# A graph attention kernel: gather indices sent by SyncE, and the weighing of values in two halves

## What was changed

SyncE sends the index columns of the next batch by a DMA from SBUF to SBUF in place of GpSimd's copy, ahead of its third load of q rows, after it has waited for all gathers of the batch before; GpSimd waits for that DMA. VectorE's `weigh` becomes two instructions of two tiles each; the first stands ahead of the sums of the scores (in the second quad of a batch behind them and `maxima_4`), the second where the whole one stood.

```diff
+        idx_in = [sem(f"idx_in_{r}") for r in range(2)]
...
+                def next_indices(old, new):
+                    if old is not None:
+                        for i in range(QB):
+                            sp.wait_ge(kv_in[old.r][i], (old.use + 1) * (16 * J))
+                    sp.dma_start(idxb[:, new.r, :], srcV[:, ds(new.B * T, T)]).then_inc(idx_in[new.r], 16)
+
                 def body(quad, batch):
-                    an = batch(0)
+                    an, old, new = batch(0), batch(-1), batch(1)
                     if an is None:
+                        if new is not None:
+                            next_indices(None, new)
                         return
                     steps = [Step(quad(i), h) for i in range(QB) for h in range(2)]
                     for i, x in enumerate(steps):
+                        if i == 2 and new is not None:
+                            next_indices(old, new)
                         b = block_of(sp, x)
...
                         pool.wait_ge(s["v_used"], x.n + 1)
                         if i == 0:
-                            held(pool)
-                            pool.tensor_copy(idxb[:, an.r, :], srcV[:, ds(x.t, T)]).then_inc(s["idx_done"], 1)
-                            pool.wait_ge(s["idx_done"], an.g + 1)
+                            pool.wait_ge(idx_in[an.r], (an.use + 1) * 16)
                         held(pool)
...
-                def weigh(x):
+                def weigh(x, half):
                     if x is None:
                         return
-                    dve.wait_ge(s["g_used"], x.n * 2 - 2 + 2 * RQ)
-                    dve.tensor_tensor(W[:, x.half, :, :, 0:HD], split(kv[:, x.r, x.tiles, D:2 * D]),
-                                      PP[:, x.r, x.tiles, :, 0].unsqueeze(3).to_broadcast([P, J, HEADS, HD]), ALU.mult
-                                      ).then_inc(s["v_used"], 1)
+                    if half == 0:
+                        dve.wait_ge(s["g_used"], x.n * 2 - 2 + 2 * RQ)
+                    two = slice(2 * half, 2 * half + 2)
+                    tiles = slice(x.i * J + 2 * half, x.i * J + 2 * half + 2)
+                    last = dve.tensor_tensor(W[:, x.half, two, :, 0:HD], split(kv[:, x.r, tiles, D:2 * D]),
+                                             PP[:, x.r, tiles, :, 0].unsqueeze(3).to_broadcast([P, 2, HEADS, HD]),
+                                             ALU.mult)
+                    if half == 1:
+                        last.then_inc(s["v_used"], 1)
...
                         edge_term(quad(i))
+                        if i != 1:
+                            weigh(quad(i - LQ), 0)
                         reduce_scores(quad(i))
                         if i == 1:
                             maxima_4(batch(-1))
-                        weigh(quad(i - LQ))
+                            weigh(quad(i - LQ), 0)
+                        weigh(quad(i - LQ), 1)
```

## The computation

```python
q = (x @ Wq + bq).reshape(n, heads, d)      # heads = 8, d = 32; k and v likewise
e = (edge_attr @ We).reshape(-1, heads, d)
kj = k[src] + e
vj = v[src] + e
alpha = einsum('ehd,ehd->eh', q[dst], kj) / sqrt(d)
m = segment_max(alpha, dst)
ex = exp(alpha - m[dst])
denom = segment_sum(ex, dst)
out = segment_sum((ex / (denom[dst] + EPS))[:, :, None] * vj, dst)
# then a gated skip: beta * xr + (1 - beta) * out
```

## The kernel as it stood

| what | value |
|---|---|
| time, median of 3 runs | 5731.09 us (5729.99 to 5733.08) |
| the profiled execution's own time | 5733.96 us |
| its span in the profile | 5732.0 us |
| busy: TensorE (PE) | 4695.1 us, 82% |
| busy: VectorE (DVE) | 4035.9 us, 70% |
| busy: GpSimd (POOL) | 3213.7 us, 56% |
| busy: ScalarE (ACT) | 2555.1 us, 45% |
| share of GpSimd's gathers (line 869) in the chain that ended last | 37% |

### Profiler output for the unedited kernel

One profiled execution on the slowest core, in us unless ns is written; L12 is line 12 of the kernel. 1 busy time (PEld: TensorE's weight loads), 2 busy tenths in 40 slices (PEclk: granted clock), 3 DMA queues, 4 the chain that ended last, 5 costly groups with the idle time before them and its releaser, 6 DMA issues.

```text
span 5732.0 us, 109329 instructions
## 1 busy us (share of the span) xinstructions
PE 4695.1 (82%) x21799; PEld 3488.3 (61%) x21800; DVE 4035.9 (70%) x7800; ACT 2555.1 (45%) x6983; POOL 3213.7 (56%) x3264
## 2 busy tenths in 40 slices
PE   5979999988879799988999788899899983229990
PEld 3467777777744677777777446777677762217660
DVE  4568888777878688788888787788787878800008
ACT  0155655555610565565555115555565653302210
POOL 2167777777711777777777117777777761140004
PEclk9999999999989899999999899999999995559995
DMA  5477777777733777777777338777777763321214
GB/s 156 146 227 231 231 230 228 230 227 229 227 115 133 233 229 229 229 232 231 230 228 218 116 131 244 229 228 232 229 229 229 231 201 110 113 92 60 90 50 132
DMA packets 555951, 1091.15 MB, mean 190 GB/s; under 512 B 92317, under 2 KB 353869, under 8 KB 555872
## 3 DMA queue, kind: packets, MB, share of 16 engines
q0 software_dynamic: 246976, 814.13, 47.3%
q1 hardware_dynamic: 301696, 269.65, 15.7%
q10 hardware_dynamic: 7200, 6.56, 0.3%
HBM read 969.02 MB, written 122.43 MB: 190 GB/s over the span
## 4 chain that ended last, share of the span: by engine, by line
POOL 39%; issue 26%; PE 16%; DVE 13%; DMA 3%; POOLq 1%; DVEq 1%; ACT 1%; SPq 0%; ACTq 0%
POOL s_ring L869 37%; PE psQ L1047 4%; PE psQ L608 4%; PE psT L622 2%; PE psA L622 2%; DMA s_ring<-kv_dram,s_idxb 2%; PE psA L1131 2%; PE psQ L1075 1%; DVE s_ring L1371 1%; DVE s_ring L1372 1%; DVE s_W L1334 1%; DVE s_zr L1335 1%; DVE s_W L1331 1%; DVE s_W L1330 1%; DVE s_W L1329 1%
## 5 line engine op out<-in xcount | busy, mean ns | idle before, releaser
L869 POOL DMA_INDIRECT s_ring<-kv_dram,s_idxb x2640 | 2872.6, 1088 | 902.4 <-issue 768.1
L1075 PE MATMUL psQ<-s_qring,s_OH 128*128 128x264 f32 x5280 | 1508.0, 412 | 163.0 <-DVE s_prod L1422 143.4
L1131 PE MATMUL psA<-s_W,s_G 128*128 128x272 f32 x5280 | 1509.7, 412 | 96.8 <-DVE psA L1506 92.2
L1416 DVE TENSOR_TENSOR s_prod<-psQ,s_ring 128x1024 f32<-128x1024 f32 x660 | 806.8, 1222 | 687.7 <-DMA s_ring<-kv_dram,s_idxb 490.0
L1075 PEld LDWEIGHTS psQ<-s_qring,s_OH 128*128 128x128 f32 x5280 | 963.2, 197 | 337.6 <-issue 189.7
L1131 PEld LDWEIGHTS psA<-s_W,s_G 128*128 128x128 f32 x5280 | 917.6, 194 | 243.8 <-issue 135.9
L916 ACT ACTIVATE s_G<-s_iota_r,s_ndl 128x128 f32<-128x128 f32 x2640 | 882.3, 392 | 12.9 <-PE psA L1055 10.7
L1431 DVE TENSOR_REDUCE s_alpha<-s_prod 128x32 f32<-128x1056 f32 x660 | 827.1, 1253 | 23.8 <-DVE s_prod L1422 0.3
L969 ACT ACTIVATE s_acc<-psA x1320 | 517.7, 392 | 726.2 <-PE psA L1118 703.6
L1495 DVE TENSOR_TENSOR s_W<-s_ring,s_PP 128x1024 f32<-128x1024 f32 x660 | 806.5, 1222 | 36.9 <-PE psA L1131 15.0
L931 ACT ACTIVATE s_OH<-psG 128x512 f32<-128x512 f32 x660 | 394.0, 597 | 611.1 <-PE psG L1064 609.5
(11 more groups left out here) (235 smaller groups left out, 4477.7 us busy)
## 6 DMA issues: line engine op xcount, KB each, us to landing
s_qring<-qx_dram SPq DMA_DIRECT2D x1320, 132.0 KB
s_ring<-kv_dram,s_idxb POOLq DMA_INDIRECT x2640
qx_dram<-s_ring POOLq DMA_DIRECT2D x75, 521.0 KB, 4.3
kv_dram<-s_ring POOLq DMA_DIRECT2D x75, 512.0 KB, 3.2
s_G<-qx_dram SPq DMA_DIRECT2D x75, 257.0 KB, 2.8
s_res<-res_dram SPq DMA_DIRECT2D x165, 64.5 KB
slots_dram<-s_prod POOLq DMA_DIRECT2D x16, 512.0 KB, 9.6
s_ring<-in_w SPq DMA_DIRECT2D x16, 512.0 KB, 4.6
```

Of the source, the lines that this page charges most:

```text
L869: pool.indirect_dma_start(kv[:, an.r, t, :], None, kv_dram, bass.IndirectOffsetOnAxis(ap=idxb[:, an.r, t:t + 1], axis=0)).then_inc(kv_in[a ...
L1075: last = pe.matmul(psQ[:, j, 0:QW], OH[:, j, :], qring[:, 2 * x.i + h, :], start=True, stop=True)
L1131: last = pe.matmul(here, G[:, q.r, q.i * J + j, :], W[:, q.half, j, :, :].rearrange("p h w -> p (h w)"), start=False, stop=True, skip_grou ...
L1416: dve.tensor_tensor(prod[:, :, :, 0:HD], split(psQ[:, :, 0:D]), split(kv[:, x.r, x.tiles, 0:D]), ALU.mult).then_inc(s["k_used"], 1)
```

## A guess before measuring

GpSimd's gathers were taken to bound the edge stage. Savings of 119 us (index copy) and 132 us (halves) summed to 251, less 20 given back, some 230, giving 5500 us, between 5425 and 5610.

## On the chip

The edit saved 3.1% of the run time.

| | before | after |
|---|---|---|
| median, us | 5732.09 (4 runs, 5729.99 to 5740.94) | 5557.37 (4 runs, 5542.15 to 5562.01) |
| the profiled execution's own time, us | 5733.96 | 5542.15 |
| span of the profile, us | 5732.0 | 5540.4 |
| gathers of the edge stages, busy, us | 2872.6 | 2769.6 |
| idle ahead of them, us | 902.4 | 871.3 |

The ratio is 0.9688, 95% interval 0.9666 to 0.9709: 175 us faster, where some 230 were forecast. The profiled execution after is the fastest of its four, so the two profiled executions are 192 us apart. In these, the edge stages took 198 us less: the gathers 103 us, and what stands between them 95. The rest of the program took 7 us more.

The account below looks back on a forecast made before the run.

Parts of the forecast that it names:

- GpSimd sets the pace: In the edge stage GpSimd never waits for a free buffer; a batch of 16 gathers takes it 23.1 us.
- The index copy goes: 0.72 us a batch, about 119 us: Removing GpSimd's index copy from between its gathers saves 0.72 us a batch, about 119 us over 165 batches.
- A gather that starts while VectorE weighs is drawn out: Edge-stage gathers begun during VectorE's weighing run longer: mean 1094 ns against 0.95 us, 2.3 us a batch lost.
- With pieces of half the length the wait halves at best; some gathers meet the second; 132 us: Splitting VectorE's weighing shortens the gathers' waits on GpSimd, saving 0.8 us a batch, 132 us in all.
- 20 us given back to TensorE and VectorE: Loss of 20 us: TensorE near its limit, reduced scores about 0.6 us later, four more VectorE instructions a batch.
- The way to the other side, q rows late because SyncE waits for four quads: Delayed q-row loads might make TensorE wait 3 us a batch, losing 495 us, about 5975 us; chance of slower 0.10.

## Review

### Why the prediction was right in direction and range, and too high in the gain

The main cause of the measured 175 us: GpSimd issues the gathers of the edge stages one behind the other, in the steady stretch (2200 to 3000 us of the profile after) without waiting for a buffer, so its time is the kernel's time there. From the first to the last gather of the three layers it took 3818.6 us before and 3620.2 after: 95 us less between the gathers, where the index copy had stood, and 103 us less in the gathers, which VectorE's weighing had drawn out. The rest of the program took 7 us more. That is 192 us between the two profiled executions; between the medians it is 175, and the 17 us of difference lie between executions, where no trace shows them. A gather is called held below when it begins while a piece of the weighing runs and takes over 1.0 us.

- *"GpSimd sets the pace."* Right, before and after: the idle time ahead of its gathers is put down, in the steady stretch after the change, to issue alone, and over the whole run only 3.9 us of it to a buffer that VectorE still held.
- *"The index copy goes: 0.72 us a batch, about 119 us."* Right. With only the indices moved to SyncE the kernel took 5600.5 us, 134 less: 114 us went from between the gathers, and 28 us from the gathers themselves, since they met the weighing at other places; the rest of the program gave 5 back. In the whole change only 95 us went from between the gathers. There, gaps of 0.7 to 0.8 us stood in place of 0.30 at 65 places, about once in two batches, and cost 27 us. The kernel with the indices alone has none of them; why they come with the halves is open.
- *"A gather that starts while VectorE weighs is drawn out."* Right, and shown. Before, of 621 gathers that began between 2200 and 3100 us, the 148 that began during the weighing or up to 0.05 us ahead of it took 1.55 us on average, the 120 at the score products 0.946 and the 134 at the sums 0.950. The score product reads one operand from PSUM and the sum reads one tensor; the weighing alone of the three reads two tensors from SBUF. With the weighing replaced by a reduction of one input, as long and written to the same places, gathers took 0.949 us on average and the kernel 5379 us. It is not a matter of the weighing's own data: a scan of the maxima with both tensors in SBUF drew 50 gathers out to 1.04 us on average, a scan of the same size with one of them in PSUM left 26 at 0.946. The Trainium skill, "SBUF — State Buffer", section "SBUF: two separate sides", says that VectorE and GpSimd share a pair of SBUF ports as an exclusive lock, and that a VectorE instruction with two SBUF inputs takes it against a GpSimd operation that reads SBUF; the traces agree (1.55 us against 0.946), though they show the hold and not the ports. In the other direction no hold shows: 275 products that began while a gather ran took 1.220 us on average, 22 that met no gather 1.222, so the traces bear the lock out for gathers only.
- *"With pieces of half the length the wait halves at best; some gathers meet the second; 132 us."* This is the term that was mis-sized. The gathers took 103 us less in the whole change, but 28 us less already with the indices moved and the weighing left whole; with the halves alone the kernel gained only 52 us. A gather that met one half alone lost little, 0.27 us on average where a whole weighing had cost 0.72. But not some, all gathers behind one held by a first half that stood apart met the second: 32 of 32 quads between 2200 and 2900 us, and the two gathers of such a quad lost 0.90 us together. A held gather ends 0.82 us after the first half and the next begins 0.30 us later, 1.13 us after that half's end; the second half began 1.08 us after it, because the sums of the scores, 1.25 us, stood between. Two runs showed that this spacing was the cost. With the edge term moved between the halves, so that the second began 1.33 us after the first had ended and the gather was already under way, the kernel took 5448.8 us; with both halves in a row behind the sums it took 5437.3. In neither was a gather held by the second half after one by the first, and both gave over 100 us more than the change.
- *"20 us given back to TensorE and VectorE."* No such cost shows: TensorE is busy 94% of the steady stretch after the change, but gathers wait there for nothing. TensorE became the main limit only with the gathers undisturbed, at 20.96 us a batch; the change's 21.9 stays above that.
- *The way to the other side, q rows late because SyncE waits for four quads.* It did not come about. SyncE waits 316.5 of 800 us for the gathers, and TensorE's expansion of q waits for no load.

The sum, by the two profiled executions: 95 us instead of 119 between the gathers and 103 instead of 132 in them, and 7 lost elsewhere against the 20 given back; by the medians, 175 us instead of some 230.

### What to carry to other kernels

When one engine's long instruction holds up another engine's steady stream, cutting it into pieces pays in full only with the right distance between the pieces: find the stream's period from the release of a held item (here 0.82 + 0.30 us) and see what runs at that moment. Sort the victim's instructions by what the other engine was doing when they began; one table of means then points at the cause. And measure the parts of a change alone and in other places: here one instruction of 0.21 us, moved, was worth 109 us.

### What the runs showed of the hardware that was not expected

- Whether a gather is held is set by the inputs of the VectorE instruction, not by its length or its output: 1.21 us of reduction with one SBUF input held up none of 129 gathers (mean 0.949 us), 1.22 us of product with two stretched those that began in it to 1.55 us on average.
- The hold acts at a gather's beginning only: before the change one that began 0.07 us ahead of the weighing took 0.94 us; after it, the 14 that began up to 0.03 us into a half took 0.95, and one that began 0.05 us into a half took 1.46.
- A product of half the size took 0.68 us, not 0.61: two halves cost VectorE about 0.14 us more in durations than one product of 1.22, though in a row they overlap to 1.28.
